# Experts of a mixture layer: the weighting of the tokens moved from one GpSimd operation to eight VectorE operations, the router's choice cut into ten steps

## What was changed

`scaled` leaves GpSimd's program. VectorE does it with eight operations, one for each expert, 64x512, placed after the chunks 4 to 11 of the block before. TensorE's chunks wait only for the experts that they read. The three parts of `pick`, of eight, seven and five chained operations, become ten parts of two or so, each with a slot of its own; the operations in them are the same. The router's slots still end at the same chunk, so 34 of them instead of 27 lie in 60 chunks. The wait of the spreading DMA counts the eight operations.

```diff
--- before.py
+++ after.py
@@ -1915,6 +1915,7 @@
 
 M_CHUNKS = 12
 M_LAG = 3
+PICKS = 10
 M_BANKED = ("xt", "logits", "wt")
 
 
@@ -1924,7 +1925,7 @@
     for j in range(UPS):
         slots.append([("xt", b, j)] + [("scale", b, j + 1)] * (j + 1 < UPS))
         slots.append([("logits", b, j)] + [("rms", b, j + 2)] * (j + 2 < UPS))
-    return slots + [[("most", b)], [], [("pick", b, 0)], [("pick", b, 1)], [("pick", b, 2)], [("wt", b)], [("base", b)], []]
+    return slots + [[("most", b)], []] + [[("pick", b, i)] for i in range(PICKS)] + [[("wt", b)], [("base", b)], []]
 
 
 def experts_timeline():
@@ -1934,7 +1935,7 @@
     events = []
     for slot in router_slots(0):
         events += slot
-    events += [("spread", 0), ("scaled", 0)]
+    events += [("spread", 0)] + [("scaled", 0, e) for e in range(M_CHUNKS - 4)]
     total = B * BLOCKS * M_CHUNKS
 
     def late(n):
@@ -1962,9 +1963,9 @@
             for k in range(M_CHUNKS):
                 if k == 0 and nb + 1 < B * BLOCKS:
                     events.append(("spread", nb + 1))
-                if k == 4 and nb + 1 < B * BLOCKS:
-                    events.append(("scaled", nb + 1))
                 events.append(("up", nb, k))
+                if k >= 4 and nb + 1 < B * BLOCKS:
+                    events.append(("scaled", nb + 1, k - 4))
                 at = q * M_CHUNKS + k + 1
                 while taken < min(at * len(beside) // of, len(beside)):
                     events += beside[taken]
@@ -2075,7 +2076,7 @@
                     b, q = divmod(nb, BLOCKS)
                     sp.wait_ge(share_stored, START + 32 * (b + 1))
                     if nb > 1:
-                        sp.wait_ge(fe_ready, START + nb - 1)
+                        sp.wait_ge(fe_ready, START + E * (nb - 1))
                     rows = shares[b][:, q * QW:q * QW + width_of(nb)]
                     sp.dma_start(spread_[nb % 2][C:P, :, 0:width_of(nb)], rows.partition_broadcast(C)).then_inc(spread_loaded[nb % 2], 16)
 
@@ -2104,18 +2105,7 @@
                     pw.tensor_tensor(rstd[:, at], var[:, at], half[:, 0:len(tiles)], ALU.pow).then_inc(rstd_ready, 1)
                     pool.wait_ge(rstd_ready, START + UPS * b + j + 1)
 
-                def scaled(nb):
-                    b, q = divmod(nb, BLOCKS)
-                    width = width_of(nb)
-                    pool.wait_ge(side_out, START + out_of("xt", b, q))
-                    if nb > 1:
-                        pool.wait_ge(up_ready, START + CHUNKS * (nb - 1))
-                    pool.wait_ge(spread_loaded[nb % 2], START + 16 * (nb // 2 + 1))
-                    whole = f[b % 2][C:P, q * QW:q * QW + width].unsqueeze(1).to_broadcast([C, E, width])
-                    pw.tensor_tensor(fe[nb % 2][C:P, :, 0:width], spread_[nb % 2][C:P, :, 0:width], whole, ALU.mult).then_inc(fe_ready, 1)
-                    pool.wait_ge(fe_ready, START + nb + 1)
-
-                does = {"rms": rms, "scaled": scaled}
+                does = {"rms": rms}
                 for kind, *which in timeline:
                     if kind in does:
                         does[kind](*which)
@@ -2160,33 +2150,40 @@
                     steps.link(v.reduce_max(most[:, :], logit[:, :, :], AX.X))
                     v.tensor_tensor(prob[:, :, :], logit[:, :, :], bcast(most[:, :], E), ALU.subtract).then_inc(less_max, 1)
 
-                def choose(values, top, chosen):
-
-                    steps.link(v.reduce_max(top, values, AX.X))
-                    steps.link(v.tensor_tensor(chosen, values, bcast(top, E), ALU.is_equal))
-                    steps.link(v.tensor_tensor(chosen, chosen, rank_b, ALU.mult))
-                    steps.link(v.reduce_max(most[:, :], chosen, AX.X))
-                    steps.link(v.tensor_tensor(chosen, chosen, bcast(most[:, :], E), ALU.is_equal))
-
                 def pick(b, part):
+
                     if part == 0:
                         dve.wait_ge(exp_ready, START + b + 1)
                         steps.link(v.reduce_sum(total[:, :], prob[:, :, :], AX.X))
                         steps.link(v.reciprocal(total[:, :], total[:, :]))
+                    elif part == 1:
                         steps.link(v.tensor_tensor(prob[:, :, :], prob[:, :, :], bcast(total[:, :], E), ALU.mult))
-                        choose(prob[:, :, :], first[:, :], is_first[:, :, :])
-                    elif part == 1:
-
+                        steps.link(v.reduce_max(first[:, :], prob[:, :, :], AX.X))
+                    elif part == 2:
+                        steps.link(v.tensor_tensor(is_first[:, :, :], prob[:, :, :], bcast(first[:, :], E), ALU.is_equal))
+                        steps.link(v.tensor_tensor(is_first[:, :, :], is_first[:, :, :], rank_b, ALU.mult))
+                    elif part == 3:
+                        steps.link(v.reduce_max(most[:, :], is_first[:, :, :], AX.X))
+                        steps.link(v.tensor_tensor(is_first[:, :, :], is_first[:, :, :], bcast(most[:, :], E), ALU.is_equal))
+                    elif part == 4:
                         steps.link(v.tensor_scalar(work[:, :, :], is_first[:, :, :], -2.0, None, ALU.mult))
                         steps.link(v.tensor_tensor(work[:, :, :], work[:, :, :], prob[:, :, :], ALU.add))
-                        choose(work[:, :, :], second[:, :], is_second[:, :, :])
-                    else:
+                    elif part == 5:
+                        steps.link(v.reduce_max(second[:, :], work[:, :, :], AX.X))
+                        steps.link(v.tensor_tensor(is_second[:, :, :], work[:, :, :], bcast(second[:, :], E), ALU.is_equal))
+                    elif part == 6:
+                        steps.link(v.tensor_tensor(is_second[:, :, :], is_second[:, :, :], rank_b, ALU.mult))
+                        steps.link(v.reduce_max(most[:, :], is_second[:, :, :], AX.X))
+                    elif part == 7:
+                        steps.link(v.tensor_tensor(is_second[:, :, :], is_second[:, :, :], bcast(most[:, :], E), ALU.is_equal))
                         steps.link(v.scalar_tensor_tensor(out=total[:, :], in0=first[:, :], scalar=1e-9, in1=second[:, :],
                                                           op0=ALU.add, op1=ALU.add))
+                    elif part == 8:
                         steps.link(v.tensor_tensor(is_first[:, :, :], is_first[:, :, :], is_second[:, :, :], ALU.add))
                         steps.link(v.reciprocal(total[:, :], total[:, :]))
+                    else:
+                        by_expert = share[:, :].rearrange("p (e t) -> p t e", t=TILES)
                         steps.link(v.tensor_tensor(prob[:, :, :], prob[:, :, :], is_first[:, :, :], ALU.mult))
-                        by_expert = share[:, :].rearrange("p (e t) -> p t e", t=TILES)
                         v.tensor_tensor(by_expert, prob[:, :, :], bcast(total[:, :], E), ALU.mult).then_inc(share_ready, 1)
 
                 def wt(b):
@@ -2204,6 +2201,17 @@
                     if n >= RH:
                         dve.wait_ge(down_ready, START + n - RH + 1)
                     v.tensor_tensor(hid[n % RH][:, 0:width], gate[u][:, 0:width], ps_b[u][:, 0:width], ALU.mult).then_inc(hid_ready, 1)
+
+                def scaled(nb, e):
+                    b, q = divmod(nb, BLOCKS)
+                    width = width_of(nb)
+                    if e == 0:
+                        dve.wait_ge(side_out, START + out_of("xt", b, q))
+                        if nb > 1:
+                            dve.wait_ge(up_ready, START + CHUNKS * (nb - 1))
+                        dve.wait_ge(spread_loaded[nb % 2], START + 16 * (nb // 2 + 1))
+                    v.tensor_tensor(fe[nb % 2][C:P, e, 0:width], spread_[nb % 2][C:P, e, 0:width], f[b % 2][C:P, q * QW:q * QW + width],
+                                    ALU.mult).then_inc(fe_ready, 1)
 
                 def add(nb):
 
@@ -2217,7 +2225,7 @@
                     steps.link(v.tensor_tensor(target, target, halves[:, :, 0, :], ALU.add))
                     v.tensor_tensor(target, target, halves[:, :, 1, :], ALU.add).then_inc(added, 1)
 
-                does = {"rms": rms, "scale": scale, "xt": xt, "logits": logits, "most": most_, "pick": pick, "wt": wt, "up": up, "add": add}
+                does = {"rms": rms, "scale": scale, "xt": xt, "logits": logits, "most": most_, "pick": pick, "wt": wt, "up": up, "scaled": scaled, "add": add}
                 for kind, *which in timeline:
                     if kind in does:
                         does[kind](*which)
@@ -2256,8 +2264,8 @@
                 def up(nb, k):
                     (b, q), width, n = divmod(nb, BLOCKS), width_of(nb), CHUNKS * nb + k
                     u, cols = n % 2, slice(q * QW, q * QW + width)
-                    if k == 0:
-                        pe.wait_ge(fe_ready, START + nb + 1)
+                    if k % 3 < 2:
+                        pe.wait_ge(fe_ready, START + E * nb + (k * P + P - 1) * E // HIDDEN + 1)
                     if n >= 2:
```

## The computation

```python
# h: 8 images of 3137 tokens of 64 channels; NE, TOPK = 8, 2; hidden units 170 for each expert
flat = _rmsnorm(x, ln2_w).reshape(-1, Cx)
probs = jax.nn.softmax(flat @ router_w.T, axis=-1)
tp, ti = jax.lax.top_k(probs, TOPK)
tp = tp / (jnp.sum(tp, axis=-1, keepdims=True) + 1e-09)
weights = jnp.sum(tp[..., None] * jax.nn.one_hot(ti, NE, dtype=flat.dtype), axis=1)
out = jnp.zeros_like(flat)
for e in range(NE):
    hh = jax.nn.silu(flat @ w1[e].T) * (flat @ w3[e].T)
    out = out + weights[:, e:e + 1] * (hh @ w2[e].T)
return x + out.reshape(Bx, Tx, Cx)
```

## Baseline

| what | value |
|---|---|
| span of the profiled execution | 14832.5 us |
| the profiled execution's own time | 14834.8 us |
| busy, whole span: PE, ACT, DVE, POOL | 87%, 77%, 41%, 10% |
| from 13900 to 14100 us, of 200 us: PE, DVE, ACT, POOL busy | 171.25, 128.56, 62.03, 75.53 us |
| granted clock, 13500 to 13700, 13900 to 14100, 14700 to 14832 us | 0.77, 0.90, 0.99 |
| multiplies of `fe` in the last image start at | 14740.23, 14759.02, 14777.81, 14796.60 us |
| a 128x512 product into `hid`, last image: starts 14768.10, 0.69 us; the matmul that reuses its PSUM buffer starts | 14769.40 us |
| `prob` times `total` in the choice, L2176, 128x200, x8 | mean 4398 ns |
| the like operations of the choice, L2166 to L2188, 128x200 | mean 366 to 368 ns |

### One profiled run, no edit

The page is one execution under the profiler, slowest core; times in us unless marked ns, Lnnn a source line. Parts: engine busy times, 40 slices in busy tenths (PEclk is TensorE's granted clock), DMA queues, the critical chain, the costliest instruction groups (busy, mean ns, idle before and its releaser), DMA issues. The chain is left out here.

```text
span 14832.5 us, 275382 instructions
## 1 busy us (share of the span) xinstructions
PE 12839.3 (87%) x107154; PEld 4394.1 (30%) x107154; DVE 6102.4 (41%) x15052; ACT 11367.3 (77%) x14143; POOL 1447.6 (10%) x1173
## 2 busy tenths in 40 slices
PE   5689989989998999899898989988777799997888
PEld 3432323323232322223232323222111333333222
DVE  5554444434343433434333434431100544444665
ACT  0078898898988898888988888899998576763333
POOL 1110000000000000000000000000000000002333
PEclk7699999999999999999999999999999798988999
DMA  0000000000000000000000000000000000002222
GB/s 17 14 7 9 8 11 7 7 12 8 8 7 10 8 9 10 10 7 8 12 8 8 6 10 11 7 9 5 4 1 7 9 16 17 12 12 49 60 53 51
DMA packets 550583, 201.51 MB, mean 14 GB/s; under 512 B 515111, under 2 KB 524434, under 8 KB 549266
## 3 DMA queue, kind: packets, MB, share of 16 engines
q1 hardware_dynamic: 549266, 183.28, 5.8%
HBM read 123.59 MB, written 59.85 MB: 12 GB/s over the span
## 5 line engine op out<-in xcount | busy, mean ns | idle before, releaser
L1278 ACT ACTIVATE probs<-ring 128x898 f32<-128x898 f32 (+1 forms) x11200 | 9326.9, 942 | 1035.7 <-PE ring L1229 1012.1
L1213 PE MATMUL acc<-probs,v 128*5 128x449 f32 x44800 | 5350.6, 546 | 755.0 <-ACT probs L1278 678.8
L1229 PE MATMUL ring<-qt,kt 32*128 32x449 bf16 (+1 forms) x22400 | 2258.1, 362 | 155.9 <-ACT probs L1278 147.3
L1229 PEld LDWEIGHTS ring<-qt,kt 32*128 32x128 bf16 (+1 forms) x22400 | 636.0, 91 | 4547.0 <-ACT probs L1278 3734.0
L1908 ACT ACTIVATE ca_probs<-ca_ring 128x1024 f32<-128x1024 f32 (+4 forms) x1744 | 1268.0, 781 | 594.6 <-PE ca_ring L1853 407.8
L1213 PEld LDWEIGHTS acc<-probs,v 128*5 128x5 f32 x44800 | 709.7, 85 | 2173.7 <-issue 2107.6
L2309 ACT ACTIVATE moe_gate<-moe_ps_a 128x512 f32<-128x512 f32 (+1 forms) x672 | 369.0, 551 | 847.1 <-PE moe_ps_b L2270 843.8
L613 POOL TENSOR_TENSOR arena<-arena,hm 128x392 f32<-128x392 f32 x512 | 438.5, 887 | 4355.1 <-DVE arena L708 4313.4
L2269 PE MATMUL moe_ps_a<-moe_f,moe_w_all 64*64 64x512 f32 (+3 forms) x1792 | 694.8, 605 | 187.8 <-DVE moe_hid L2206 163.6
L1853 PE MATMUL ca_ring<-ca_qkt 128*128 128x512 bf16 (+4 forms) x3488 | 769.1, 337 | 16.0 <-ACT ca_probs L1908 14.4
L1875 PE MATMUL ca_acc<-ca_probs,ca_v 128*17 128x512 f32 (+4 forms) x6976 | 741.8, 501 | 29.9 <-issue 29.3
(11 more groups left out here) (346 smaller groups left out, 12142.9 us busy)
## 6 DMA issues: line engine op xcount, KB each, us to landing
moe_spread<-shares SPq DMA_DIRECT2D x48, 1024.0 KB
ca_x<-seq SPq DMA_DIRECT2D x16, 800.0 KB, 5.5
w_x<-tokens SPq DMA_DIRECT2D x512, 12.2 KB
tokens<-arena SPq DMA_DIRECT2D x512, 12.2 KB
w_x<-padded SPq DMA_DIRECT2D x512, 12.2 KB
padded<-arena SPq DMA_DIRECT2D x512, 12.2 KB
x<-seq SPq DMA_DIRECT2D x8, 800.0 KB, 5.5
moe_x<-x SPq DMA_DIRECT2D x8, 800.0 KB, 9.7
```

What stands on the lines that cost most here:

```text
L1213: ins = mm.matmul(acc[32 * h:32 * h + D + 1, 0:WIDTHS[qb]], v[b % 2][0:keys_of(t), t, 4 * hg + h, :], probs[0:keys_of(t), h % 2, 0:WIDTHS[ ...
L1229: ins = mm.matmul(ring[0:keys_of(t), n % RING, h % 2, 0:WIDTHS[qb]], kt[s % 2][rows, t * P:t * P + keys_of(t)], qt[s % 2][rows, qb * WIDE: ...
L1278: sc.activation(pb[n % PROBS][0:keys_of(t), :, 0:width], ring[0:keys_of(t), n % RING, :, 0:width], ACT.Exp).then_inc(exp_done, 1)
```

## Timing with the edit

Run time stayed within half a per cent, down by 0.46%.

The changed kernel takes 14770.69 us (median of five runs, 14764.76 to 14772.74), the kernel before 14836.94 us; the ratio is 0.9954 with a 95% interval of 0.9941 to 0.9967. It is faster by 66 us. The forecast was 145 us, 14692 us, with a range of 14650 to 14765 us.

A forecast was written before the change was run, and what follows sets the result against it. TensorE was taken to set the experts stage's pace, held up by VectorE operations stretched beside GpSimd's multiply. Gains of 145, 28 and 8 us, together 180, less 35 given back, net about 145: predicted 14692 us, range 14650 to 14765.

The forecast's parts named there:

- The GpSimd operation held VectorE up, and removing it is worth about 180 us: Experts stage: GpSimd's 8.90 us multiply stretches VectorE's operations and makes TensorE wait; removing it gains together 180 us.
- The parts of the 180 us: Experts stage: 21 scale stretches (4.9 us wait, 2 us slow clock each), 145 us; 7 in the choice, 28; start, 8.
- The part of the forecast for the choice, 32 us of stretch: Router's choice: some 32 us of stretching goes; taken as 7 stretches at 4 us of gain, 28 us.
- The size of one added operation, 0.65 us: Each block: eight added VectorE operations of about 0.65 us each, 5 us in the block's 18.8.
- VectorE has room; a product comes 0.2 us later, inside 0.6 us of slack: Blocks of the experts stage: added multiplies delay VectorE's product about 0.2 us, within the 0.6 us it is early.
- The 35 us set aside for the router's company: Beside the router: scale, square, sum and the added multiply meet between two products, giving back 35 us.
- I had priced the clock only behind the long stalls: TensorE after each of 21 scale stretches: 2 us of slow clock, counted as gain within the 145 us.
- The small steps of the choice move the same work, a few microseconds: Router's choice: splitting it into small steps moves the same work, an effect of a few microseconds.
- The start, 8 us: Start of the experts stage: the first chunk needs one eighth of the multiply, gaining about 8 us.

## Review

### Why the prediction was too high: VectorE gave back 118 us and not 35

The forecast was 145 us less, from 180 us gained and 35 us given back; measured are 66 us less. The gain came out as forecast, and the give-back was more than three times as large.

The first figure is the median time, in us; "none" leaves the multiply out of every engine and so a part of the result. The second figure is the experts stage alone, in the one profiled execution. The stages ahead of it, which no kernel here changes, differ by up to 19 us between the profiled executions (they end at 13476.4 to 13495.4 us).

| the router's choice | multiply on GpSimd | on VectorE | none |
|---|---|---|---|
| three long chains, 27 slots | 14836.94 to 14844.11; 1347.9 | 14737.00; 1252.4 | 14652.81; 1164.3 |
| ten steps, 34 slots | 14840.24; 1347.2 | 14770.69; 1287.7 | 14628.12; 1131.8 |

**The main cause of the 66 us.** Taking the multiply off GpSimd is worth 190 us (14842.35, the kernel before in the same comparison, to 14652.81, the long chains kept). The eight VectorE multiplies take 84 us of it back (to 14737.00), and the closer slots that come with the ten steps another 34 (to 14770.69). The three terms leave 72 us; they come from three comparisons, in which the kernel before itself moved by 7 us. In the stage alone the same three terms are 184, 88 and 35 us and leave the 60 us that the stage fell by. With the multiply gone from every engine and everything else as changed, the kernel is 143 us faster than the changed one, so this is the price of the eight multiplies in the layout that was built.

**The GpSimd operation held VectorE up, and removing it is worth about 180 us: right.** Measured 190 us, and 184 us in the stage. While the 8.90 us multiply ran on GpSimd, two VectorE products that read only SBUF took 7.39 us, and TensorE ran dry behind them; the scale operation's mean of 1478 ns fell to 419 ns. The Trainium skill's "SBUF — State Buffer", section "SBUF: two separate sides", states that VectorE operations with two SBUF inputs and GpSimd instructions that read SBUF take a shared pair of ports as an exclusive lock for a whole instruction. The trace of before agrees: the pair of products ended at 13616.00 us, after GpSimd's operation (13615.38 us), while a product with one PSUM input took its usual 0.69 us beside it:

```profile
13607.34 0.69 DVE L2206 TENSOR_TENSOR moe_hid<-moe_gate,moe_ps_b 128x512 f32<-128x512 f32 x1 [1.36 <-ACT moe_gate L2309]
```

The parts of the 180 us came out too: 131 us of waits, 42 us of slow clock and 8 us at the start. From the first addition of a block's result to the last, the kernel before and the one with no multiply and the long chains are 1235.24 and 1065.73 us apart: TensorE's idle time fell from 167.5 to 41.6 us, by 126 us, and its busy time for the same matmuls from 1067.7 to 1024.2, by 44 us. These are that stretch (us of the window, PE, PEld, DVE, ACT and POOL busy, granted clock, DMA) in the kernel before, with no multiply and the long chains, with the VectorE multiplies and the long chains, and in the changed kernel:

```profile
13591.44:14826.68 1235.24, 1067.72 (x5495) 351.78 (x5495) 760.72 (x1259) 406.25 (x728) 465.93 (x99) 0.92 0.26 54
```

```profile
13576.20:14641.93 1065.73, 1024.18 (x5517) 337.59 (x5515) 598.62 (x1258) 407.78 (x730) 43.23 (x46) 0.98 0.30 63
```

```profile
13591.80:14741.50 1149.70, 1061.00 (x5507) 343.85 (x5506) 877.04 (x1689) 407.07 (x729) 43.24 (x46) 0.96 0.28 58
```

```profile
13578.68:14758.24 1179.56, 1070.11 (x5495) 345.75 (x5494) 876.15 (x1682) 406.90 (x729) 42.23 (x45) 0.95 0.27 56
```

In the changed kernel TensorE is busy 1070.1 us, as long as before. So of what the clock gave back when the long stalls went, nothing is left, and the whole gain is idle time, which fell from 167.5 to 109.5 us. (The part of the forecast for the choice, 32 us of stretch, is eight operations of 4398 ns where 367 ns is usual, from the table of the time before and not from the rows named beside it.)

**The size of one added operation, 0.65 us: right.** 384 of them have a mean of 690 ns (the narrow block's own 64, of 128 columns, 290 ns), and eight in a row took 4.93 us, 0.62 each:

```profile
13536.71 4.93 DVE L2213 TENSOR_TENSOR moe_fe<-moe_spread,moe_f 64x512 f32<-64x512 f32 x8 [11.41 <-DMA moe_spread<-shares]
```

The Trainium skill's "VectorE: DVE Perf Modes", section "The perf-mode tier table", has `tensor_tensor` in fp32 from SBUF at 1x only, with 2293 ns for 2048 elements. The trace agrees: from 290 ns at 128 elements and 690 ns at 512 it is 1.04 ns for each further element, which carried on to 2048 gives an estimate of 2290 ns.

**"VectorE has room; a product comes 0.2 us later, inside 0.6 us of slack": the step that failed.** It was read off a wide block of the last image, where it nearly holds: 18.8 us became 19.4. It was carried over to blocks that it does not describe. The 35 us set aside for the router's company were far too few: with the long chains kept, the multiplies made the stretch above 84.0 us longer, 47 us of it TensorE's idle time and 37 us slower matmuls. By the distances between additions 33 us of the 84 lie in the one around the narrow block, and each of the other six distances of an image is 0.9 to 1.6 us longer.

- The narrow block was not looked at. Its chunks took about 0.63 us, and eight of its twelve got a full-width multiply behind their product. VectorE's round became 1.04 us, and the distance between two additions around this block went from 13.2 to 18.2 us in the mean: 5.0 us in each of seven images, 35 us by itself. Part of it is the clock: in one image the granted clock was 0.70 and 0.62 in the 10 us in and behind the block, and 1.00 there with no multiply. Moving four of the eight multiplies to the block behind gave only 11 us, not clear of noise (20 in the stage); the clock still fell, to 0.72 and 0.60, and the distance was still 17.5 us in the mean.
- Beside the router, operations of 0.4 to 0.75 us now queue together with the multiply between two products. In one image of the changed kernel TensorE's idle time is 16.5 us, and 4.3 us with no multiply on any engine.
- No price was put on the clock for many short gaps. In that image TensorE is busy 139.47 us with the multiplies and 129.72 without for the same matmuls, granted clock 0.93 and 1.00. That is 10 of the 22 us that the image loses. I had priced the clock only behind the long stalls, as something that would come back.

The chain that ended last shows the new place of VectorE, in one image of the changed kernel from 14019 us:

```profile
by line: PE moe_ps_a L2277 30.1%; PE moe_ps_o L2291 14.9%; DVE moe_fe L2213 12.6%; issue 10.7%; DVE moe_hid L2203 10.1%; PE moe_side L2253 2.9%; ACT moe_gate L2317 2.9%; PE moe_ps_t L2299 2.7%; DVE moe_f L2140 1.9%; PE moe_ps_b L2278 1.7%; 
```

**"The small steps of the choice move the same work, a few microseconds": wrong in this company.** Ten steps in place of three chains change nothing with the multiply on GpSimd (14840.24), gain 25 us with no multiply, and cost 34 us with the multiplies on VectorE. The operations are the same; what differs is that seven more slots in the same 60 chunks push the router's norms and transposes together. TensorE's wait for the transposed tokens went to 33.0 us, from 9.2 us with the long chains and the same multiplies. With ten steps but the router's slots at their old distance the kernel took 14727.27 us, 43 us less than the changed one, and that wait was 9.2 us again. So it is the closer slots that cost. What the split itself gains beside the VectorE multiplies is 10 us (14737.00 to 14727.27), which is not clear of noise.

**The start, 8 us: right.** TensorE's one wait for the first multiply fell from 20.8 to 12.8 us.

**What stays open.** The division of the 84 us, 33 in the distance around the narrow block and 51 elsewhere, 47 idle and 37 slower matmuls, is read from traces; no run removes the multiplies from one kind of block alone, and how much of the slow clock begins in the narrow block is not known. That it is the order of operations on VectorE and not its total that costs is shown for the router's slots, where the same operations at other distances gave 43 us; for the multiplies themselves it is an inference.

### What to carry to other kernels

A slack read in one stretch is good for that stretch: when an operation is added to an in-order engine, price it in the narrowest block and in the most crowded one, not in the quiet one. Work that splits into more slots should keep the distance of the slots already there; here the same instructions at their old distance were worth 43 us. And when a long stall on one engine is exchanged for many small delays on another, count the clock on both sides of the exchange.

### What the runs showed that I had not expected

- The ten steps change sign with their company: -4 us (within noise) with the multiply on GpSimd, -25 us with none, +34 us with the multiplies on VectorE.
- With waits of 2.4 us at most, the granted clock of a whole image is 0.93 with the multiplies and 1.00 without; it is lowest, 0.71, in the image's last 16 us, at the end of the narrow block and behind it. Over the stage this takes back all that the end of the long stalls had given: TensorE is busy 1067.7 us before and 1070.1 us after. The clock's two levels, 1.2 and 2.4 GHz, show in the matmul of 64x512 that took 1.22 us behind the narrow block and 0.69 us where the clock is full.
- Taking four of eight multiplies out of the block where VectorE was the slowest engine gave 11 us, not clear of noise, when the distance around that block was 35 us too long in all; the clock fell there as before.
